# Last stage of a graph network: the node pass reads feature-major rows that are scaled and turned early, and 24 places hold finished edge rows

**Trace summary.** One profiled execution on the slowest core, in us unless ns is written; L12 is line 12 of the kernel. 1 busy time (PEld: TensorE's weight loads), 2 busy tenths in 40 slices (PEclk: granted clock), 3 DMA queues, 4 the chain that ended last, 5 costly groups with the idle time before them and its releaser, 6 DMA issues. The chain is left out here.

```text
span 3486.2 us, 49454 instructions
## 1 busy us (share of the span) xinstructions
PE 2828.0 (81%) x13076; PEld 1422.2 (41%) x13076; DVE 2771.5 (80%) x4488; ACT 1694.3 (49%) x3638; POOL 2150.9 (62%) x1964
## 2 busy tenths in 40 slices
PE   5776899999899876996899997666666388888887
PEld 0002344444444444442344442444443245545454
DVE  8994788888889874564456665999998499999996
ACT  5664555555555531442455553333333266666664
POOL 6777777777777773777000001888888775655555
PEclk9999999999999975998899998788887689898988
DMA  7884333333333221643333333666666344444442
GB/s 223 247 250 123 82 88 91 91 88 88 90 88 91 82 58 52 196 131 87 100 110 110 110 109 97 194 202 200 200 199 191 98 143 134 139 139 132 141 134 78
DMA packets 351673, 453.83 MB, mean 130 GB/s; under 512 B 84215, under 2 KB 185318, under 8 KB 351466
## 3 DMA queue, kind: packets, MB, share of 16 engines
q10 hardware_dynamic: 166014, 258.72, 23.3%
q1 hardware_dynamic: 122732, 133.74, 12.2%
q0 software_dynamic: 62720, 58.88, 8.3%
HBM read 287.97 MB, written 168.59 MB: 131 GB/s over the span
## 5 line engine op out<-in xcount | busy, mean ns | idle before, releaser
L462 POOL DMA_INDIRECT Gr<-in_x,gidx x784 | 835.7, 1066 | 257.8 <-issue 231.7
L1418 POOL DMA_INDIRECT Gr<-y_rows,gidx x392 | 496.3, 1266 | 614.0 <-DMA gidx<-in_src_groups 494.9
L1429 POOL DMA_INDIRECT out_rows<-Oe,sidx x392 | 425.7, 1086 | 276.2 <-ACT Oe L1493 181.4
L1111 ACT ACTIVATE R<-ps,b1c 128x512 f32<-128x512 f32 x294 | 202.2, 690 | 348.6 <-PE ps L1222 333.1
L1222 PE MATMUL ps<-XT,w 64*128 64x512 f32 x1176 | 293.8, 618 | 0.0
L1211 PE MATMUL ps<-R,w 128*64 128x512 f32 x1176 | 286.2, 607 | 1.2 <-ACT R L1111 0.7
L1160 DVE TENSOR_SCALAR R<-ps,b1c 128x512 f32<-128x512 f32 x294 | 220.6, 751 | 81.6 <-PE ps L1222 76.4
L1074 POOL DMA_INDIRECT z_rows<-late,late_idx x208 | 202.7, 974 | 115.2 <-issue 65.9
L773 DVE TENSOR_TENSOR_SCAN GM<-ps,GM,X_nodes 128x512 f32<-128x512 f32 x194 | 247.5, 1276 | 1.0 <-ACT ps L670 0.4
L472 POOL DMA_INDIRECT z_rows<-Os,oidx x184 | 190.3, 1034 | 63.6 <-issue 53.4
L553 PE MATMUL ps<-wfq,GM 128*128 128x64 f32 x1568 | 223.1, 304 | 2.3 <-DVE GM L773 2.3
(11 more groups left out here) (226 smaller groups left out, 6700.3 us busy)
## 6 DMA issues: line engine op xcount, KB each, us to landing
X_nodes<-in_x ACTq DMA_DIRECT2D x196, 256.0 KB, 3.1
X_edges<-x_ends ACTq DMA_DIRECT2D x196, 256.0 KB, 2.7
z_rows<-hn ACTq DMA_DIRECT2D x98, 256.0 KB, 2.1
x_ends<-Gr SPq DMA_DIRECT2D x98, 256.0 KB, 2.1
Zt<-z_rows SPq DMA_DIRECT2D x98, 256.0 KB
y_rows<-Y SPq DMA_DIRECT2D x98, 256.0 KB
Y_nodes<-y_rows ACTq DMA_DIRECT2D x98, 256.0 KB, 3.2
out_rows<-On ACTq DMA_DIRECT2D x98, 256.0 KB
```

The source lines that it names most:

```text
L462: eng.indirect_dma_start(out=Gr[:, t.slot(), 2 * g + side, :], out_offset=None, in_=a["x"], in_offset=bass.IndirectOffsetOnAxis(ap=gidx[:, ...
L1111: eng.activation(R[:, t.slot(1, 2), 0, k], pH[2 * k][:, :], ACT.Relu, bias=b1c[:, k:k + 1]).then_inc(relu_a, 1)
L1418: eng.indirect_dma_start(out=Gr[:, i % RING, g, :], out_offset=None, in_=y_rows, in_offset=bass.IndirectOffsetOnAxis(ap=gidx[:, EU - 1 - i ...
L1429: eng.indirect_dma_start(out=out, out_offset=bass.IndirectOffsetOnAxis(ap=sidx[:, i, g:g + 1], axis=0), in_=Oe[:, i % RING, g, :], in_offs ...
```

**Old kernel.**

| what | value |
|---|---|
| time, median of 3 runs | 3472.88 us (3470.78 to 3476.72) |
| profiled execution, its own time | 3487.94 us |
| its span in the profile | 3486.2 us |
| PE busy | 2828.0 us, 81% |
| DVE busy | 2771.5 us, 80% |
| ACT busy | 1694.3 us, 49% |
| POOL busy | 2150.9 us, 62% |
| output rows `On` of the node pass, first to last start | 2196.5 to 2667.4 us |
| scatters of `Oe`, first to last start | 2776.3 to 3477.0 us |

**Computes.**

```python
        x = x + ff                               # y, the rows that the third stage writes
        x = _batch_norm(x, gamma2, beta2)        # per feature: y * scale + shift
        return x
    # outside, with x the input of the whole network
    x = x + _L0_gnn_ref(h, edge_index, ...)
    h = jnp.maximum(_layernorm(x, axis=-1), 0.0)
    x = x + _L1_gnn_ref(h, edge_attr_64, ...)    # h @ W_kernel + W_bias: h, Q, K, V
    # nodes = h + segment_sum(sigmoid(Q[receivers] + K[senders] + e @ We) * V[senders], receivers)
```

**Modification.** The third stage also stores its feature-major tiles as `y_cols`, before it turns them. In the node pass of the last stage the tile of y comes from `y_cols`; the batch norm's scale and shift are one ScalarE activation with a scale and a bias for each partition, at lag 1, first in ScalarE's step; TensorE turns the result to rows, at lag 1, first in its step; VectorE adds x to it from PSUM. VectorE's multiplication by the scale, its addition of x to that and its addition of the shift are gone. The loads of a tile are issued one step ahead, at the end of ScalarE's step. `Oe` has 24 places in place of 4.

```diff
+    y_cols = dram("y_cols", (NT, P, 512))
...
+                            eng.dma_start(y_cols[i - ET], YT[:, t.slot(4)]).then_inc(cols_stored[t.slot(4)], 16)
                             eng.dma_start(tiles(y_rows)[i - ET], Y[:, t.slot(4)]
                                           ).then_inc(y_stored[t.slot(4)], 16)
...
+                            eng.wait_ge(cols_stored[s], 16 * (n // RING))
...
-            Oe = sb(c, "Oe", [P, RING, GROUPS, D])
+            HELD_OUT = 24
+            Oe = sb(c, "Oe", [P, HELD_OUT, GROUPS, D])
             fold2 = sb(c, "fold2", [1, 2, D])
+            fold2t = sb(c, "fold2t", [1, 2, 2, D])
+            col2 = sb(c, "col2", [P, 2])
             pT, pE, pV, pO = ps[0:2], ps[2:4], ps[4:6], ps[6:8]
             pS, pD = ps[0], ps[1]
+            pY = ps[2:4]
...
-                            in_=Oe[:, i % RING, g, :], in_offset=None, bounds_check=last_row,
-                            oob_is_err=False).then_inc(scattered[i % RING], 16)
-                for s in range(RING):
-                    eng.wait_ge(scattered[s], 16 * GROUPS * len(range(s, EU, RING)))
+                            in_=Oe[:, i % HELD_OUT, g, :], in_offset=None, bounds_check=last_row,
+                            oob_is_err=False).then_inc(scattered[i % HELD_OUT], 16)
...
+                def load(t, lag):
+                    await_free(eng, n_.xf_ready, t, lag)
+                    for dst, src in ((n_.Y, y_cols), (n_.X, tiles(a["x"]))):
+                        eng.dma_start(dst[:, t.slot(lag)].rearrange("p j d -> p (j d)"),
+                                      src[t.unit(lag)]).then_inc(n_.loaded[t.slot(lag)], 16)
+
                 def nodes(t):
-                    if t.has(0, NT):
-                        await_free(eng, n_.v2_ready, t, 0)
-                        for dst, src in ((n_.X, a["x"]), (n_.Y, y_rows)):
-                            eng.dma_start(dst[:, t.slot()].rearrange("p j d -> p (j d)"),
-                                          tiles(src)[t.unit()]).then_inc(n_.loaded[t.slot()], 16)
+                    if t.first(0):
+                        load(t, 0)
+                    if t.has(1, NT):
+                        y = n_.Y[:, t.slot(1)].rearrange("p j d -> p (j d)")
+                        await_slot(eng, n_.loaded, t, 1, 32)
+                        eng.activation(y, y, ACT.Identity, bias=col2[:, 1:2], scale=col2[:, 0:1]).then_inc(y_scaled, 1)
                     if t.has(4, NT):
                         await_unit(eng, turned, t, 4)
                         await_free(eng, proj_ready, t, 4)
2414.98 0.83 PE L1691 MATMUL ps<-ident,hn_s 128*128 128x128 f32 x4 [0.32 <-DVE hn_s L1592]
...
2415.85 0.60 ACT L1467 ACTIVATE HT_s<-ps 128x512 f32<-128x512 f32 x1 [2.66 <-PE ps L1691]
...
2416.58 1.12 PE L1680 MATMUL ps<-bh,ones 128*128 128x512 f32 x2 [0.77 <-ACT HT_s L1467]
...
2417.47 0.63 ACT L1385 ACTIVATE sq_nodes<-xc_nodes 128x512 f32<-128x512 f32 x1 [0.60 <-DVE xc_nodes L1373]
2417.53 1.05 PE L1683 MATMUL ps<-whh,HT_s 128*128 128x128 f32 x8
...
2418.97 0.42 ACTq L1462 DMA_DIRECT2D Y_nodes<-y_rows  x1 -1469,6 +1484,8 2414.98 0.83 PE L1691 MATMUL ps<-ident,hn_s 128*128 128x128 f32 x4 [0.32 <-DVE hn_s L1592]
...
2415.85 0.60 ACT L1467 ACTIVATE HT_s<-ps 128x512 f32<-128x512 f32 x1 [2.66 <-PE ps L1691]
...
2416.58 1.12 PE L1680 MATMUL ps<-bh,ones 128*128 128x512 f32 x2 [0.77 <-ACT HT_s L1467]
...
2417.47 0.63 ACT L1385 ACTIVATE sq_nodes<-xc_nodes 128x512 f32<-128x512 f32 x1 [0.60 <-DVE xc_nodes L1373]
2417.53 1.05 PE L1683 MATMUL ps<-whh,HT_s 128*128 128x128 f32 x8
...
2418.97 0.42 ACTq L1462 DMA_DIRECT2D Y_nodes<-y_rows  x1
                         deviation(eng, t, n_)
                     if t.has(2, NT):
                         square(eng, t, n_)
+                    if t.has(-1, NT):
+                        load(t, -1)
                     if t.has(7, NT):
                         await_unit(eng, on_ready, t, 7)
                         eng.dma_start(tiles(out)[t.unit(7)], On[:, t.slot(7)]).then_inc(rows_stored[t.slot(7)], 16)
...
                     if t.has(7, EU):
                         await_unit(eng, out_ready, t, 7)
-                        await_slot_free(eng, scattered, t, 7, 16 * GROUPS)
-                        eng.activation(Oe[:, t.slot(7)].rearrange("p g d -> p (g d)"),
+                        u = t.unit(7)
+                        if u >= HELD_OUT:
+                            eng.wait_ge(scattered[u % HELD_OUT], 16 * GROUPS * (u // HELD_OUT))
+                        eng.activation(Oe[:, u % HELD_OUT].rearrange("p g d -> p (g d)"),
                                        pO[t.slot(7, 2)][:, 0:GROUPS * D], ACT.Copy).then_inc(oe_ready, 1)
...
+                for q in range(2):
+                    link(eng.tensor_copy(fold2t[:, :, q], fold2[:, :, :]))
                 eng.sem_inc(folded, 1)
                 eng.wait_ge(spread, 1)
+                eng.tensor_copy(col2[:, :], pO[1][:, 0:2]).then_inc(col2_ready, 1)
...
                 def nodes(t):
-                    if t.has(2, NT):
-                        await_slot(eng, n_.loaded, t, 2, 32)
-                        if not t.first(2):
-                            await_unit(eng, n_.v2_ready, t, 3)
-                        eng.tensor_tensor(n_.v1[:, :, :], n_.Y[:, t.slot(2)],
-                                          sc2b[:, :].unsqueeze(1).to_broadcast([P, ROWS, D]),
-                                          ALU.mult).then_inc(n_.v1_ready, 1)
                     if t.has(6, NT):
                         await_unit(eng, proj_ready, t, 6)
                         await_slot_free(eng, rows_stored, t, 6)
                         eng.tensor_tensor(On[:, t.slot(6)], n_.xf[:, t.slot(6)].rearrange("p j d -> p (j d)"),
                                           pO[t.slot(6, 2)][:, :], ALU.add).then_inc(on_ready, 1)
                     if t.has(2, NT):
-                        plus_x(eng, t, n_)
+                        await_slot(eng, n_.loaded, t, 2, 32)
+                        await_unit(eng, y_turned, t, 2)
+                        await_free(eng, on_ready, t, 2)
+                        eng.tensor_tensor(n_.xf[:, t.slot(2)].rearrange("p j d -> p (j d)"),
+                                          n_.X[:, t.slot(2)].rearrange("p j d -> p (j d)"),
+                                          pY[t.slot(2, 2)][:, :], ALU.add).then_inc(n_.xf_ready, 1)
                     if t.has(4, NT):
                         await_unit(eng, n_.rstd_ready, t, 4)
                         await_unit(eng, n_.xc_ready, t, 4)
2414.98 0.83 PE L1691 MATMUL ps<-ident,hn_s 128*128 128x128 f32 x4 [0.32 <-DVE hn_s L1592]
...
2415.85 0.60 ACT L1467 ACTIVATE HT_s<-ps 128x512 f32<-128x512 f32 x1 [2.66 <-PE ps L1691]
...
2416.58 1.12 PE L1680 MATMUL ps<-bh,ones 128*128 128x512 f32 x2 [0.77 <-ACT HT_s L1467]
...
2417.47 0.63 ACT L1385 ACTIVATE sq_nodes<-xc_nodes 128x512 f32<-128x512 f32 x1 [0.60 <-DVE xc_nodes L1373]
2417.53 1.05 PE L1683 MATMUL ps<-whh,HT_s 128*128 128x128 f32 x8
...
2418.97 0.42 ACTq L1462 DMA_DIRECT2D Y_nodes<-y_rows  x1 -1594,11 +1615,9 2414.98 0.83 PE L1691 MATMUL ps<-ident,hn_s 128*128 128x128 f32 x4 [0.32 <-DVE hn_s L1592]
...
2415.85 0.60 ACT L1467 ACTIVATE HT_s<-ps 128x512 f32<-128x512 f32 x1 [2.66 <-PE ps L1691]
...
2416.58 1.12 PE L1680 MATMUL ps<-bh,ones 128*128 128x512 f32 x2 [0.77 <-ACT HT_s L1467]
...
2417.47 0.63 ACT L1385 ACTIVATE sq_nodes<-xc_nodes 128x512 f32<-128x512 f32 x1 [0.60 <-DVE xc_nodes L1373]
2417.53 1.05 PE L1683 MATMUL ps<-whh,HT_s 128*128 128x128 f32 x8
...
2418.97 0.42 ACTq L1462 DMA_DIRECT2D Y_nodes<-y_rows  x1
                             in1=n_.rstd[:, t.slot(4)].unsqueeze(2).to_broadcast([P, ROWS, D]),
                             op0=ALU.max, op1=ALU.mult).then_inc(n_.h_ready, 1)
                     if t.has(2, NT):
-                        plus_shift(eng, t, n_)
+                        row_sums(eng, t, n_)
                     if t.has(3, NT):
                         sum_squares(eng, t, n_)
-                    if t.has(2, NT):
-                        row_sums(eng, t, n_)
                     if t.has(2, NT):
                         center(eng, t, n_)
 
...
+                           start=True, stop=True)
+                for k in range(2):
+                    mm = eng.matmul(pO[1][:, k:k + 1], fold2t[:, k].rearrange("o t d -> o (t d)"), ones[0:1, 0:1],
+                                    start=True, stop=True)
+                mm.then_inc(spread, 1)
...
                 def nodes(t):
+                    if t.has(1, NT):
+                        await_unit(eng, y_scaled, t, 1)
+                        await_free(eng, n_.xf_ready, t, 1, 2)
+                        for g in range(4):
+                            mm = eng.transpose(pY[t.slot(1, 2)][:, g * P:g * P + P],
+                                               n_.Y[:, t.slot(1), 2 * g:2 * g + 2].rearrange("p j d -> p (j d)"),
+                                               ident[:, :])
+                        mm.then_inc(y_turned, 1)
```

(25 more changed lines are left out.)

**Effect.** Run time went up by 8.3%.

| | before | after |
|---|---|---|
| time, median of 4 runs | 3474.8 us (3470.8 to 3476.9) | 3766.96 us (3762.5 to 3771.0) |
| ratio, 95% interval | | 1.0826 (1.0802 to 1.0851) |
| profiled execution, its own time | 3487.94 us | 3762.51 us |
| its span | 3486.2 us | 3760.7 us |
| `On`, first to last start | 2196.5 to 2667.4 us | 2196.0 to 2991.7 us |

In the diff of the change, timeline rows of before (lines that begin with a time such as 2414.98) stand at two places where stretches of code are left out; they are no part of the change.

The account below looks back on a forecast made before the run. The prediction took a closed loop of ScalarE and TensorE, 7.1 us a step, to bound the node pass: 3472.9 us + 218 for the longer pass - 48 for the 24 places = 3643 us, range 3570 to 3705.

Parts of the forecast that it names:

- projection: Node pass, TensorE: its projection of a tile was put at 2.00 us of each step.
- second turn: Node pass, TensorE: turning the normalized rows, which ScalarE's copy waits for, was put at 0.83 us of each step.
- scaling: Node pass, ScalarE: scaling the y tile first in its step, estimated at about 0.63 us from the square of the same shape.
- turn of y: Node pass, TensorE: turning the scaled y tile first in its step was put at 0.83 us.
- Three VectorE operations replaced by one: Node pass: VectorE falls from eight operations, 4.88 us a step, to six, about 3.65; 120 us saved if nothing else bound.
- strongest way to the other side: Node pass: ScalarE and TensorE overlap enough that VectorE still bounds at 3.65 us a step, about 3305 us; chance of faster 0.06.
- The loop itself: Node pass: ScalarE and TensorE wait for each other within a step, so a step becomes the sum of their work.
- The size of that sum: Node pass: a step adds up to 7.2 us, taken as 7.1 against 4.88 before, about 218 us longer over 98 steps.
- copy to square: Node pass, ScalarE: from the copy's start to the square's start, put at 1.02 us of each step.
- square to scaling: Node pass, ScalarE: from the square's start to the end of the last of three DMA issues, put at 1.92 us.
- The 24 places: Edge results after the node pass: more places in Oe remove the one long wait for a free place, 47.8 us.
- The stage before: The stage ahead of the last one: it only gains stores on an idle queue, no time added.

**Why the kernel became slower, and where the prediction was right and wrong.**

The main cause is shown: the new node pass closes a loop between ScalarE and TensorE, two engines that each run their instructions in order. In a step ScalarE scales a tile, TensorE turns it before its projection and before the turn of the normalized rows, and ScalarE's copy of that second turn stands ahead of its square and its DMA issues, behind which the next scaling stands. The sum of all of these is the step: 8.20 us in the mean of the pass, in place of the 4.85 us that VectorE's eight operations took. Over the node pass that is +324.8 us. With TensorE's turn of y put last in its step, and nothing else changed, the kernel took 3327.9 us; with the scaling and its loads one step earlier and TensorE's order kept, 3325.6 us; both at 3.75 us a step and 4.5% faster than before. Both do the same work and the same transfers as the change that took 3767.0 us.

- Three VectorE operations replaced by one, and what that is worth when nothing else binds. The prediction put six operations at 3.65 us a step and named as its strongest way to the other side a VectorE-bound kernel of about 3305 us. Right in mechanism and nearly in size, but not for this order: with the loop open the step was 3.75 us, VectorE busy for 97.29 us in 100, and the time 3326 to 3328 us. The change has this gain in it and hides it.
- The loop itself, a step as the sum of ScalarE's and TensorE's work. Right: in the changed kernel a traced step runs copy, square, issues, scaling, turn of y, projection, second turn, copy, one engine after the other, 8.10 us.
- The size of that sum, added up to 7.2 us from rows of before and taken as 7.1. This is the step that failed, and with it the range, which ended at 3705 us. Term by term, predicted and in the traced step: copy to square 1.02 and 0.96; square to scaling 1.92 and 1.72; scaling 0.63 and 0.87; turn of y 0.83 and 0.90; projection 2.00 and 3.01; second turn 0.83 and 0.64. The difference is the projection. Its 2.00 us (start to end; the 3.01 are from its start to that of the second turn) came from a step of before in which TensorE ran at its upper clock. In the new loop TensorE waits 3.6 us for each scaling, the granted clock fell from a mean of 0.85 to 0.70, and the turn of y and most of the projection ran at the lower of the two levels (1.2 GHz, the upper being 2.4). The prediction named the clock ("more where the clock is at its lower level") and gave it no term. The Trainium skill ("TensorE: Matmul & The Clock Gate", "Why this matters for your kernels") warns against idle gaps of TensorE between bursts, after which it is back at half rate; this trace agrees, with the 3.6 us of waiting in each step and the clock falling to 0.70 as its busy time fell from 67 to 58 us in 100.
- What the clock adds to that sum, as an estimate. The traced step is one of the shorter ones: in every second step the second turn ran at the lower level too, and over 23 steps from 2300 to 2500 us the step has a mean of 8.52 us (8.20 is that of the whole pass, whose ends lack part of the work), with 0.90 for the turn of y, 3.20 for the projection and 0.88 for the second turn. In the last step that has a turn of y, from 2974.43 us, all three ran at the upper level and took 0.50, 1.76 and 0.63. With these the mean step would be 6.4 us. So by this estimate the loop alone makes the node pass slower than the 4.85 us of before, and the clock adds about 2 us a step.
- The second mis-sized term, 0.24 us, is the scaling: priced by the square of the same shape, 0.63 us, it takes 0.81 us, and 0.06 us more pass before the turn starts. The 0.18 us are put down to its scale and its bias, both read per partition; no run changed them, but an activation of 128x512 in the third stage that reads one bias per partition (L1115) took 0.69 us, where the copy without any took 0.60. By the Trainium skill ("ScalarE: Activation LUTs", "What ACT_TABLE_LOAD costs") each such operand adds about 93 ns; two of them make 0.19 us, and the trace's difference of 0.18 us agrees.
- The 24 places, -48 us, with the remark that with a longer node pass the gathers are over before the first result anyway. Both right: the stretch after the node pass is 49.8 us shorter, and alone beside the old node pass the places gained 42.5 us. But in the changed kernel it is the late node pass and not the places that does it: with the places set back to 4 the time changed by 1.1 us. What they are worth with the loop open, where the first result came at 2602.4 us and the first scatter at 2745.0, no run isolates.
- The stage before, called free of cost with its added stores. Right: the first `On` starts at 2196.0 us after 2196.5.

The direction was therefore right and the size too small: +170 us predicted against +292 measured. Of the 122 us between them 98 x (8.20 - 7.1) = 108 us is the mis-sized step; the other 14 are less than the 18 us by which the difference of the medians exceeds that of the spans.

The loop was also taken apart by one term. With ScalarE's three DMA issues moved ahead of its copy, where it waits anyway, the loop lost the 1.2 us from square to scaling, the step fell from 8.20 to 6.66 us and the time from 3767.0 to 3617.5 us.

**What to carry to other kernels.**

In a software pipeline write down, for each engine, the order of its instructions in a step and with which step's result of another engine each is fed; if a path goes from one engine to the other and back within one step, the step cannot be shorter than that path, whatever the shares of busy time are. A new operation at the head of two engines' steps closes such a path unless the second engine takes a tile that the first finished a step earlier: here one step of lead, or the end of one engine's order, was worth 440 us. When a step is built from the parts of a loop, TensorE's parts should be priced at both clock levels: here the loop in which TensorE waited most was the one in which it ran slowest.

**What the runs showed of the hardware.**

- TensorE's clock made this loop cost twice. Busy 67 us in 100 gave a mean granted clock of 0.85, 58 us 0.70, 64 us 0.75, and 85 us 1.00. In a step of after the four matmuls of the turn of y, behind an idle stretch, took 1.11 us, and the four of the normalized rows at the end of the same step 0.60 us, but 1.06 us at the end of the step before it.
- GpSimd's gathers of y rows, from 2400 to 2500 us, took 1.31 us in the mean before (81.40 us for 62), beside a VectorE that was 99% busy, and 1.07 us after (78.00 for 73), beside 45%. With the loop open they took 1.19 us (79.88 for 67), beside 97%: between the two. The medians of all 392 hide this, 1464, 1011 and 1011 ns. At nearly the same share of VectorE, what differs from before is that three operations with both inputs in SBUF are gone and the one that came in reads PSUM. That these three slowed the gathers is argued only; no run tested it, and it was off the path here.
- In the node pass with the loop open the transfers moved 253 GB/s with the DMA engines busy for a share of 0.80, and VectorE, busy for 97.29 us in 100, was still the limit.
